# Attention and gated feed-forward on one core: a new order of the pieces within a batch, one list for each group

## The edit

`order` becomes a pair of lists, one for each group. The evacuations of q and k by ScalarE get places of their own (`qh`, `kh`), apart from the matmuls `q`, `k` and VectorE's residues `ql`, `kl`. ScalarE's first normalisation is parted in two: the two squares (`oa`) and the copy (`rc`), apart from `o`. Which pieces there are, their operands, banks and semaphores stay.

```diff
--- before.py
+++ after.py
@@ -107,11 +107,16 @@
 
 
     NKG = NK // G
-    order = ("v", "st", "mx", "nm", "vl", "st", "po", "pv", "norm", "mx", "st", "mx", "st", "mx", "q", "st", "mx", "ql",
-             "st", "po", "pv", "o", "mx", "st", "k", "mx", "kl", "st", "sqr", "xr", "po", "pv", "mx", "st", "mx", "st",
-             "po", "pv", "ln", "var", "mx", "st", "den", "mx", "rstd", "x", "y", "mx")
-    XL = order[order.index("nm"):].count("mx")
-    assert order.count("mx") == XG and order.count("st") == NKG and order.count("po") == order.count("pv") == NI
+    order = (("st", "st", "v", "po", "mx", "nm", "st", "st", "mx", "o", "st", "vl", "mx", "st", "mx", "q", "qh",
+               "oa", "st", "mx", "mx", "pv", "po", "st", "ql", "mx", "sqr", "st", "mx", "k", "st", "x", "mx", "st",
+               "mx", "pv", "po", "kh", "kl", "rc", "pv", "po", "ln", "mx", "mx", "var", "pv", "den", "y", "rstd"),
+             ("po", "mx", "nm", "st", "st", "q", "st", "mx", "st", "mx", "norm", "qh", "pv", "ql", "st", "mx", "mx",
+               "st", "xr", "po", "pv", "st", "mx", "st", "mx", "k", "st", "mx", "po", "kh", "mx", "st", "st", "mx",
+               "pv", "po", "pv", "kl", "ln", "den", "mx", "mx", "y"))
+    XL = XG - order[0][:order[0].index("nm")].count("mx")
+    assert sum(o.count("mx") for o in order) == NX and all(o.count("st") == NKG for o in order)
+    assert order[0][order[0].index("nm"):].count("mx") + order[1][:order[1].index("nm")].count("mx") == XG
+    assert all(o.count("po") == o.count("pv") == NI for o in order)
 
     with ExitStack() as ctx:
         def sb(name, shape, dt=F32):
@@ -284,17 +289,15 @@
             nx = XG + XL
             nk = len(item_of[0])
             for g in range(G):
-                sums = 0
-                for what in order:
+                seen = {"po": 0, "pv": 0}
+                for what in order[g]:
                     if what == "st":
                         if nk < NK or left:
                             seq.append((what, nk))
                         nk += 1
-                    elif what == "po":
-                        seq.append((what, g * NI + sums))
-                    elif what == "pv":
-                        seq.append((what, g * NI + sums))
-                        sums += 1
+                    elif what in ("po", "pv"):
+                        seq.append((what, g * NI + seen[what]))
+                        seen[what] += 1
                     elif what in ("ln", "den", "y"):
                         seq.append((what, g))
                     elif what == "mx":
@@ -305,21 +308,17 @@
                         if g == 0 or left:
                             seq.append((what, g + 1))
                     elif what in ("v", "vl"):
-                        if g == 0 and left:
+                        if left:
                             seq.append((what, 1))
-                    elif what in ("q", "ql", "k", "kl"):
+                    elif what in ("q", "qh", "ql", "k", "kh", "kl"):
                         if left > g:
                             seq.append((what, G + 1 if g == 0 else 2 * G))
                     elif what == "x":
-                        if g == 0 and left == 2:
+                        if left == 2:
                             seq.append((what, 2))
                     elif what == "xr":
-                        if g == 1:
-                            seq.append((what, 0))
-                    elif what == "norm":
-                        if g == 1 and before:
-                            seq.append((what, -1))
-                    elif g == 0 and before:
+                        seq.append((what, 0))
+                    elif before:
                         seq.append((what, -1))
             return seq
 
@@ -842,8 +841,10 @@
 
             def batch(b, par, before, left):
                 for what, k in steps(before, left):
-                    if what == "o":
-                        first_norm_a(b - 1)
+                    if what == "oa":
+                        first_norm_squares(b - 1)
+                    elif what == "rc":
+                        first_norm_copy(b - 1)
                     elif what == "xr":
                         wait(act, s_x_again, 16 * (b + 1))
                         wait(act, s_o, b)
@@ -854,9 +855,9 @@
                         denominator_ln(b, k)
                     elif what == "den":
                         denominator(b, k)
-                    elif what == "q":
+                    elif what == "qh":
                         q_evac(b + k // G, k % G)
-                    elif what == "k":
+                    elif what == "kh":
                         k_evac(b + k // G, par if k // G == 2 else 1 - par, k % G)
                     elif what == "rstd":
                         first_norm_b(b - 1)
@@ -870,11 +871,15 @@
                 wait(act, s_den_ln, G * b + g + 1)
                 A(rden[:], rden[:], ACT.Exp, scale=-1.0).then_inc(s_rden, 1)
 
-            def first_norm_a(n):
+            def first_norm_squares(n):
                 wait(act, s_o, n + 1)
                 wait(act, s_x1, n)
                 A(sq_hi[:], bank_b[:], ACT.Square).then_inc(s_sq, 1)
                 A(sq[:], bank_b[:], ACT.Square).then_inc(s_sq, 1)
+
+            def first_norm_copy(n):
+                wait(act, s_o, n + 1)
+                wait(act, s_x1, n)
                 A(rc[:], bank_b[:], ACT.Copy).then_inc(s_rc, 1)
 
             def first_norm_b(n):
@@ -926,7 +931,8 @@
             act.wait_ge(s_prep, PREP_ALL)
             a_chunk(0, 0)
             a_chunk(0, 1)
-            first_norm_a(NB - 1)
+            first_norm_squares(NB - 1)
+            first_norm_copy(NB - 1)
             a_round(0, 0)
             for c in range(2, FC):
                 a_chunk(0, c)
```

## What the kernel has to compute

```python
q = (x @ wq).reshape(Bq, Tq, N_KV, N_REP, HEAD_DIM)
k_lat = (x @ wk_down).reshape(Bq, Tq, N_KV, D_LAT)
v_lat = (x @ wv_down).reshape(Bq, Tq, N_KV, D_LAT)
k = jnp.einsum('bkhl,ld->bkhd', k_lat, wk_up)
v = jnp.einsum('bkhl,ld->bkhd', v_lat, wv_up)
scores = jnp.einsum('bqhrd,bkhd->bhrqk', q, k) * scale
scores = jnp.where(causal, scores, jnp.finfo(scores.dtype).min)
probs = jax.nn.softmax(scores, axis=-1)
y = jnp.einsum('bhrqk,bkhd->bqhrd', probs, v).reshape(Bq, Tq, N_HEADS * HEAD_DIM)
x = _layernorm(x + y @ wo)
# feed-forward of x (the _tlin are matmuls with scaled weights)
h = jax.nn.silu(_tlin(x, w1_w, w1_s)) * _tlin(x, w2_w, w2_s)
h = jax.nn.gelu(_tlin(h, h1_w, h1_s), approximate=False)
h = jax.nn.gelu(_tlin(h, h2_w, h2_s), approximate=False)
return _layernorm(x + _tlin(h, w3_w, w3_s))
```

## Where the time went without the edit

| | before |
|---|---|
| time, median of 3 | 974.73 us |
| profiled execution: its own time / span | 974.6 / 972.9 us |
| TensorE busy (share of span) | 896.9 us (92%) |
| VectorE busy | 651.8 us (67%) |
| ScalarE busy | 561.4 us (58%) |
| GpSimd busy | 292.4 us (30%) |
| granted TensorE clock over the span | 0.965 |

### Its profile

How to read it: one execution, slowest core, us unless ns; L and a number is a source line. 1 busy time by engine, 2 the same in 40 slices (tenths; PEclk the granted TensorE clock), 3 DMA queues, 4 the chain that set the end, 5 groups by cost and what they waited for, 6 DMA issues and landing times.

```text
span 972.9 us, 18005 instructions
## 1 busy us (share of the span) xinstructions
PE 896.9 (92%) x5186; PEld 587.2 (60%) x5186; DVE 651.8 (67%) x1825; ACT 561.4 (58%) x1005; POOL 292.4 (30%) x572
## 2 busy tenths in 40 slices
PE   5889899999999999999999788999999999999994
PEld 4535455555554555555554356777777777777773
DVE  3787966776667676767687135767666667676763
ACT  2134655565646555655556547666666666666662
POOL 1012323232323332332333322333333333333331
PEclk9588999999999999999999979999999999999997
DMA  5314223222322233222311000000000000000000
GB/s 156 106 42 115 50 57 89 67 59 57 81 71 68 47 76 77 66 52 68 85 48 46 2 1 1 11 12 11 11 11 11 11 11 11 11 11 11 11 12 22
DMA packets 30163, 42.89 MB, mean 44 GB/s; under 512 B 9648, under 2 KB 10800, under 8 KB 29872
## 3 DMA queue, kind: packets, MB, share of 16 engines
q1 hardware_dynamic: 28928, 42.05, 16.5%
q10 hardware_dynamic: 1200, 0.41, 0.2%
HBM read 12.54 MB, written 4.19 MB: 17 GB/s over the span
## 4 chain that ended last, share of the span: by engine, by line
PE 47%; issue 25%; DVE 12%; POOL 11%; ACT 3%; DMA 1%; POOLq 1%; SPq 1%; DVEq 0%; ACTq 0%
PE bank_max L570 7%; POOL qs L478 6%; PE bank_pv L612 5%; PE bank_pv L692 5%; PE bank_s L602 5%; PE bank_pv L693 4%; PE bank_pv L623 4%; PE bank_b L671 3%; POOL newton_t L474 2%; PE bank_a L503 2%; PE bank_a L504 2%; PE bank_a L505 2%; DVE mx L1042 2%; PE bank_a L529 2%; DVE mx L1038 1%
## 5 line engine op out<-in xcount | busy, mean ns | idle before, releaser
L837 ACT ACTIVATE probs<-bank_s 128x512 f32<-128x512 f32 (+1 forms) x352 | 187.2, 559 | 144.2 <-PE bank_s L602 140.9
L570 PE MATMUL bank_max<-ks,qs 96*128 96x256 f32 (+2 forms) x512 | 177.2, 389 | 39.0 <-DVE mx L1042 17.7
L1042 DVE CUSTOM_DVE_ANT_0 bank_max<-bank_max,max_mask 128x384 f32<-128x384 f32 (+1 forms) x256 | 157.5, 637 | 81.2 <-issue 79.2
L692 PE MATMUL bank_pv<-qs,h_hi 128*128 128x512 f32 x512 | 206.9, 404 | 2.3 <-POOL qs L478 0.9
L693 PE MATMUL bank_pv<-qs,h_hi 128*128 128x512 f32 x512 | 203.1, 397 | 0.0
L570 PEld LDWEIGHTS bank_max<-ks,qs 96*128 96x128 f32 x512 | 95.2, 198 | 132.9 <-DVE mx L1042 53.8
L602 PE MATMUL bank_s<-qs,ks 98*128 98x512 f32 (+1 forms) x352 | 145.0, 414 | 2.0 <-ACT probs L837 2.0
L441 POOL TENSOR_TENSOR gate<-mean_of 128x1 f32<-128x1 f32 x128 | 25.2, 197 | 374.8 <-ACT probs L837 374.8
L904 ACT ACTIVATE tmp<-bank_pv,sh 128x512 f32<-128x512 f32 x128 | 88.2, 689 | 76.1 <-PE bank_pv L693 54.5
L692 PEld LDWEIGHTS bank_pv<-qs,h_hi 128*128 128x128 f32 x512 | 97.1, 190 | 34.6 <-POOL qs L478 11.1
L693 PEld LDWEIGHTS bank_pv<-qs,h_hi 128*128 128x128 f32 x512 | 97.2, 190 | 21.8
(11 more groups left out here) (190 smaller groups left out, 1475.2 us busy)
## 6 DMA issues: line engine op xcount, KB each, us to landing
qs<-q_hi SPq DMA_DIRECT2D x252, 64.0 KB, 2.0
x_f<-xT_dram SPq DMA_DIRECT2D x32, 256.0 KB, 2.7
qs<-q_lo SPq DMA_DIRECT2D x128, 64.0 KB, 2.0
out_dram<-tmp SPq DMA_DIRECT2D x16, 256.0 KB, 2.0
qs<-nmT SPq DMA_DIRECT2D x64, 8.0 KB, 1.9
tmp<-h1T_dram SPq DMA_DIRECT2D x1, 1024.0 KB, 5.0
tmp<-h2T_dram SPq DMA_DIRECT2D x1, 1024.0 KB, 5.6
tmp<-wqT_dram SPq DMA_DIRECT2D x1, 512.0 KB, 3.4
```

The lines of the kernel that those rows point to most:

```text
L570: last = mm(bank_max[x % 2][:, m * 256:m * 256 + width], qs[0:K3, par, at:at + P], ks[0:K3, par, g, 0:width], start=(m == 0), stop=not both)
L692: mm(dst, w_hi, m_hi, start=start, stop=False)
L837: A(probs_of(j)[:, h:h + n, :], bank_s[k % 2][:, 0:n * width_of[j]].rearrange("p (h t) -> p h t", h=n), ACT.Exp).then_inc(s_exp, 1)
L1042: V.tensor_tensor_reduce(scores, scores, max_mask[:, T - width:T], 1.0, LOWEST, ALU.add, ALU.max, mx[:, at:at + 1]).then_inc(s_mx, 1)
```

## Forecast, written ahead of the run

It took attention to be bound by TensorE and VectorE work badly spread within a batch, neither full. Two thirds of a 30 us ceiling, 1.3 us x 15 = 20 us, with nothing from feed-forward, gave 955 us, range 936 to 976.

## On the chip

Faster: a run takes 4.5% less time than it did.

| | before | after |
|---|---|---|
| time, median | 974.66 us (4 runs) | 930.82 us (929.19 to 933.4, 4 runs) |
| profiled execution: its own time / span | 974.6 / 972.9 us | 929.19 / 927.5 us |
| TensorE busy, 5186 matmuls | 896.9 us (92%) | 876.2 us (94%) |
| VectorE busy | 651.8 us | 652.9 us |
| ScalarE busy | 561.4 us | 565.6 us |

The ratio is 0.9553, with a 95% interval of 0.9529 to 0.9576: faster, by 43.8 us. The batch is the distance between starts of the v projection, (312.3 - 216.4)/3 before and (320.8 - 206.7)/4 after. Of the 45.4 us between the two spans, 43.3 lie ahead of the last output projection (its last start went from 567.5 to 524.2 us), so attention brings nearly all of it.

A forecast was written before the change was run, and what follows sets the result against it.

The forecast's parts named there:

- What bounds a batch: Attention: TensorE waits for VectorE to free one of two banks, 31.1 us between 60 and 525 us; neither engine full.
- the ceiling by recorded gaps: Attention: the most that ending TensorE's recorded idle time could save, 2 us x 15 batches = 30 us.
- stretched matmuls beside the gaps: TensorE in attention: matmuls lengthened next to its idle gaps, which may hide some more time; no size given.
- The discount by a third: Attention: two thirds of the ceiling counted, 20 us, as 11 of 12 maxima stay behind each reduction and group two lacks TensorE work.
- The way to the slower side: Attention: q waits for v's evacuation, holding up an exponential and TensorE's scores; 0.6 us a batch, 984 us; slower 0.17.

## Afterwards

### Why the prediction was wrong in size

- **What bounds a batch was read rightly.** The forecast said that TensorE loses its time waiting for VectorE to free one of the two banks of the maxima, because their work is badly spread within a batch, with neither engine full. It holds. Before, a batch took 31.97 us and TensorE's recorded waits for maxima were 31.1 us from 60 to 525 us; after, 28.53 us and 7.9 us from 60 to 490 us, and the chain of work that ended last stays on TensorE through a whole batch (263.89 to 292.40 us). The granted clock over the span was the same (0.965 and 0.966). VectorE's busy time did not change (651.8 and 652.9 us).
- **The main cause is TensorE's own sequence in the two new lists.** With TensorE's pieces in the new order and VectorE's and ScalarE's placed as the old lists have them, the kernel took 946.4 us, 29 us less than before, and TensorE's waits for the maxima fell to 7.0 us. That is two thirds of the 43.8 us. VectorE's new places add some 6 us to that: with only ScalarE's parts put back in the new order it took 940.2 us. ScalarE's own places add the last 9 us or so. The three parts are read off in this order of adding them; in another they could differ, and TensorE's old sequence with the other engines' new places was not run. ScalarE's parts moved alone in the old order gave 983.6 us, though there the copy came too late and made the variance wait 8.1 us.
- **The step that failed is the sum: "the ceiling by recorded gaps is 2 us x 15 batches = 30 us", of which two thirds was counted, 20 us.** The forecast was 955 us with 936 as its low end; it came to 930.82. The gaps are only a little over half of what the old order cost TensorE. With the same 5186 matmuls its busy time fell by 20.7 us, and 18.9 of these lie in the matmuls of the maxima (177.2 to 158.3 us, mean 389 to 368 ns). Before, a pair of 256-wide ones took 0.51 us in the records right behind a wait of 1.08 us, 0.50 us right behind values, and 0.40 us in an unbroken stretch. Over nine batches at a granted clock of 1.00 a batch lost 2.06 us of idle time and 1.35 us of recorded work; by an estimate from the starts of its matmuls at least 0.86 us of the 1.35 sat in those directly ahead of a wait (0.55) or behind one (0.31). The rest was not parted. The forecast named "stretched matmuls beside the gaps" and gave them no price.
- **The discount by a third was wrong too.** It rested on the second group, which was to keep too little TensorE work. After the change TensorE was busy for all of the 11.40 us from 281.00 to 292.40 us, nearly the whole second group of a batch, with VectorE at 9.15. The first list alone, with the old second one, gave 946.9 us; the rest of the gain came with the second.
- **The way to the slower side did not come about.** q, ordered behind the evacuation of v, was to hold up ScalarE's exponentials. After the change TensorE's waits show one of 0.4 us for v and one of 0.4 us for an exponential.
- **None of the single moves that were tried brings it.** Taking the two VectorE pieces away from the boundary of the groups brought 5 us. Putting only the key sums and values of the new order back to their old places lost everything (1000.7 us, the waits for the maxima back at 26.6 us from 60 to 530 us; 32.5 us a batch where the granted clock was 1.00). Moving only them into the new places of the old order cost 68 us (1044.7 us); they then stood before their masked exponentials, and waited 22.1 us for them; with the scores moved as well it was 1003.9 us. Moving three maxima ahead in the old order, into a stretch where VectorE sat idle for 2.8 us, gave 978.5 us: the idle time went to another place, and its sum stayed. Which other places the gain needs beside the late key sums and values (of the projections, of the variance, of the last maximum of a group) stays open.

### What to carry to other kernels

When two engines of a pipeline with two buffers are each well below full and wait for each other, the price of the waits can be more than the recorded gaps. Compare, from start to start, the matmuls directly ahead of a wait and behind it with the same ones in an unbroken stretch, and add the difference. The mean over a whole group of matmuls is no gauge for it: with the key sums and values put back it was 364 ns for the maxima, less than the 368 ns after the change, though the waits were back. The order is to be judged as a whole: the aim, as we read these runs and not tested by itself, is that each stretch of TensorE's sequence between two handovers is about as long as the other engine's work that falls into it. The runs do show that mending one place can just move the idle time on. Where engines walk a common list, taking apart what waits for a matmul and the matmul itself was worth some 9 us more here, in the new order; but late pieces must be followed to whoever waits for them.

### What was not expected of the hardware

The rounding of x, a VectorE copy of 128x512 from SBUF to SBUF, took three times depending on where it stood: 0.43 us after the change, 0.69 us before, 1.17 us when moved behind the residue of k. In the last place GpSimd was at a subtraction of two SBUF tiles (1.28 us, from 264.51 to 265.79 us); the copy began at 264.90 and ended at 266.07, 0.28 us behind GpSimd's end. Before, a GpSimd selection ended at 266.15, and the copy, from 265.74, at 266.43, again 0.28 us behind it. After the change it took 0.42 to 0.43 us in every batch from 100 to 450 us; in every second one its first 0.07 us overlapped the end of such a subtraction, at no cost. The Trainium skill, page "SBUF — State Buffer", section "SBUF: two separate sides", says that VectorE in some modes and GpSimd take a shared port pair in turn, each for a whole instruction; the spans of 0.69 and 1.17 us agree with that, though no run shows the port itself. A piece moved to even the load grew by 0.74 us here, through an engine that is not in the wait at all.
